# New order tables, a table of its own for the last batch, and router logits with the router columns as weights

## The edit

The router logits: before, a tile of tokens was the weights and the 8 router columns were streamed; now 8 router columns are the weights in each of four column groups, and 2 x 32 tokens are streamed. The logits then stand with experts on partitions, and VectorE transposes them in blocks of 32x32. All order tables are rewritten, and the last batch gets a table of its own, LAST.

```diff
 def bodies():
     yield -1, OPENING
     for b in range(B):
-        yield b, ORDER
+        yield b, ORDER if b < B - 1 else LAST
     yield B, CLOSING
...
                 elif kind == "RL":
                     jb_free(j)
-                    for i in range(2):
-                        pe.wait_ge(s["rt_done"], NT * t + 2 * n + i + 1)
-                        for k in range(NF):
-                            last = nc.tensor.matmul(jbs[j][:, i * E:(i + 1) * E], x2_t[:, i, k, :], rwc[:, k, :],
-                                                    start=(k == 0), stop=(k == NF - 1))
+                    pe.wait_ge(s["rt_done"], NT * t + 2 * n + 2)
+                    for k in range(NF):
+                        for i in range(HG):
+                            last = nc.tensor.matmul(jbs[j][i * HD:i * HD + E, 0:2 * HD], rwc[:, k, :],
+                                                    x2_t[:, :, k, i * HD:(i + 1) * HD], start=(k == 0), stop=(k == NF - 1))
                     last.then_inc(s["rl_mm"], 1)
...
                 elif kind == "RS":
-                    link = chain(s["rs_chain"], 6 * r)
-                    logits, cand = by_tile(jbs[j][:, 0:2 * E]), by_tile(jbs[j][:, 2 * E:4 * E])
+                    link = chain(s["rs_chain"], 7 * r)
+                    across = jbs[j][:, 2 * HD:4 * HD].rearrange("p (n e) -> p n e", e=HD)
+                    logits, cand = across[:, :, 0:E], across[:, :, E:2 * E]
                     dve.wait_ge(s["rl_mm"], r + 1)
+                    link(nc.vector.transpose(jbs[j][:, 2 * HD:4 * HD], jbs[j][:, 0:2 * HD]))
```

The tables, at the start of each engine's list (the rest is rewritten in the same manner; an item of a batch that does not exist is skipped, though it still takes its turn of the banks):

```diff
 ORDER = {
     "PE": [
-        "~OP0 ~OPb0 ~OPc0 ~OPd0 1M11 0S14 0S15 1M12 1M13 ~OP1 ~OPb1 ~OPc1 ~OPd1 1M14 1M15 V3 Vb3 Vc3 ~RT0 Vd3 1MT",
+        "~OP0 1M11 2Kd ~OPb0 ~OPc0 ~OPd0 1M12 0S15 ~OP1 ~RT0 1M13 ~OPb1 ~OPc1 V3 ~OPd1 Vb3 Vc3 1M14 Vd3 1M15 ~RT1 0P2 1MT",
...
 OPENING = {
     "PE": [
-        "^0K ^0Kb ^0Kc ^0Kd ^T4 ^T5 ^T6 ^T7 ^0Q ^0Qb ^0Qc ^0Qd ^0M0 ^0M1 ^0M2 ^0M3 ^0M4 ^0M5 ^0M6 ^1Q ^1Qb ^1Qc",
+        "^0K CS ^T4 ^0Kb ^0Kc ^0Kd ^T5 ^T6 ^T7 ^0Q ^0Qb ^0Qc ^0Qd ^0M0 ^0M1 ^0M2 ^0M3 ^0M4 ^0M5 ^1Q ^1Qb ^0M6 ^1Qc ^0M7",
...
 CLOSING = {
     "PE": [
-        "~OP0 ~OPb0 ~OPc0 ~OPd0 ~OP1 ~OPb1 ~OPc1 ~OPd1 ~OP2 ~OPb2 ~OPc2 ~OPd2 ~RT0 ~RT1 TO0 ~OP3 ~RT2 ~RL0 ~OPb3",
+        "~OP0 ~OPb0 ~OPc0 ~OPd0 ~OP1 ~OPb1 ~OPc1 ~OPd1 ~RT0 ~OP2 ~OPb2 ~OPc2 ~OPd2 ~OP3 TO0 ~RT1 ~OPb3 ~OPc3 ~OPd3 ~RL0",
```

More of the change, by code:

```diff
@@ L50 @@
     "SP": [
-        "~~RW2 ~DR1 ~~RW3 1SQ 1SK 2SQ ^DC0 2SK ^DC1 ^DC2 ^DC3 ~RW0 ~RW1 ~DR2 ~DR3 3SQ ^DX0 ^DX1 3SK ^DX2 ^DX3 DR0",
-        "^0SQ ^0SK",
+        "~~RW3 ^DC0 2SQ 2SK ^DC1 ^DC2 ~RW0 ^DC3 ~RW1 ~DR2 ~DR3 3SQ ^DX0 ^DX1 3SK ^DX2 ^DX3 ^0SQ ^0SK ^1SQ DR0 DR1 ^1SK",
+        "~RW2",
     ],
     "PE": [
[11 rows of a table removed]
[10 rows of a table added]
     ],
     "ACT": [
[6 rows of a table removed]
[5 rows of a table added]
     ],
     "DVE": [
[6 rows of a table removed]
[5 rows of a table added]
     ],
     "POOL": [
-        "~OP0 ~~LR1 ~2A4 ~2A5 ~3A0 ~3A1 ~3A2 ~3A3 ~3A4 ~3A5 0A0 0A1 0A2 0A3 0A4 ~OP1 ~LR0 0A5 1A0 ^C0 1A1 ^C1 ^C2",
-        "1A2 1A3 ~OP2 ^C3 ~OP3 1A4 1A5 ^LX0 ^LX1 2A0 2A1 ^LX2 ^LX3 2A2 2A3",
+        "LX3 ~2A2 ~2A3 ~2A4 ~2A5 ~3A0 ~3A1 ~3A2 ~3A3 ~3A4 ~3A5 ~OP0 0A0 0A1 ~OP1 0A2 0A3 0A4 ~LR0 0A5 1A0 ^C0 1A1 ^C1 ^C2",
+        "1A2 ~OP2 ~OP3 ^C3 1A3 1A4 1A5 ^LX0 ~LR1 ^LX1 2A0 2A1 ^LX2",
     ],
@@ L90 @@
     "SP": [
-        "^DC0 ^DC1 LW1 ^DC2 ^DC3 ^DX0 LW0 ^DX1 LC ^DX2 LW2 ^DX3 LW3 ~RW2 ^0SK ~RW3 ^0SQ",
+        "^DC0 ^DC1 ^DC2 LW1 ~RW2 ^DC3 ^DX0 LC LW0 ^DX1 ^DX2 ^DX3 LW2 ^0SK LW3 ~RW3 ^0SQ ^1SQ ^1SK",
     ],
     "PE": [
[5 rows of a table removed]
[4 rows of a table added]
     ],
     "ACT": [
[4 rows of a table removed]
[3 rows of a table added]
     ],
     "DVE": [
[3 rows of a table removed]
[3 rows of a table added]
     ],
     "POOL": [
-        "^C0 ^C1 ^C2 ^C3 ^LX0 ^LX1 ^LX2 ^LX3",
+        "^C0 ^C1 ^C2 ^C3 ^LX0 ^LX1 ^LX2",
+    ],
+}
+LAST = {
+    "SP": [
+        "^DC0 ~~RW3 2SQ ^DC1 ^DC2 ^DC3 ~DR2 2SK ~DR3 ^DX0 ^DX1 ~RW0 ^DX2 ^DX3 ~RW1 DR0 3SQ 3SK ^0SQ ^0SK",
+    ],
[11 rows of a table added]
+    ],
+    "ACT": [
[6 rows of a table added]
+    ],
+    "DVE": [
[6 rows of a table added]
+    ],
+    "POOL": [
+        "LX3 ^LX0 ~2A2 ~2A3 ~2A4 ~2A5 ~3A0 ~3A1 ^C0 ~3A2 ~3A3 ~3A4 ~3A5 ~OP0 ^LX1 0A0 0A1 ~OP1 ^C1 0A2 0A3 ^C2 ^C3 ~LR0",
+        "0A4 0A5 1A0 1A1 1A2 1A3 ~OP2 ^LX2 1A4 ~OP3 ^LX3 1A5 2A0 2A1 2A2 2A3",
     ],
@@ L117 @@
     "SP": [
-        "~DR1 ~~RW2 ~~RW3 ~DR2 W0 W1 W6 W2 W3 W4 W5 W7 ~DR3 EB ~RW0 ~RW1 ~RW2 ~RW3",
+        "W0 W1 W6 ~DR1 W2 W3 W4 ~~RW2 ~~RW3 ~DR2 W5 W7 ~DR3 EB ~RW0 ~RW1 ~RW2 ~RW3",
     ],
     "PE": [
[5 rows of a table removed]
[5 rows of a table added]
     ],
     "ACT": [
[4 rows of a table removed]
[4 rows of a table added]
     ],
     "DVE": [
[5 rows of a table removed]
[4 rows of a table added]
     ],
     "POOL": [
[5 rows of a table removed]
[5 rows of a table added]
     ],
```

## The computation

```python
xn = layernorm(x)
Q, K, V = xn @ Wq.T + bq, ctx @ Wk.T + bk, ctx @ Wv.T + bv        # 16 heads of 32
attn = softmax(Q K^T / sqrt(32)); heads = attn V
x = x + tanh(g_xattn) * (heads @ Wo.T + bo)
xt = layernorm(x).reshape(4096, 512)
logits = xt @ router_w + router_b                                 # router_w is 512 x 8
gate, idx = max(softmax(logits)), argmax(logits)
x = x + tanh(g_ffn) * gate * (xt @ expert_w[idx] + expert_b[idx])
```

## Baseline

| | before |
|---|---|
| median of 3 runs | 1176.91 us (1176.36 to 1187.41) |
| span of the profiled execution | 1199.1 us |
| TensorE (PE) busy | 1095.3 us, 91% |
| VectorE (DVE) busy | 746.3 us, 62% |
| ScalarE (ACT) busy | 559.9 us, 47% |
| GpSimd (POOL) busy | 664.4 us, 55% |
| chain that ended last | PE 67%, DVE 8%, issue 8%, POOL 8% |
| row maxima, VectorE, 128x1 from 128x512 | 512 of 682 ns |

### One profiled run, no edit

How to read it: one execution, slowest core, us unless ns; L and a number is a source line. 1 busy time by engine, 2 the same in 40 slices (tenths; PEclk the granted TensorE clock), 3 DMA queues, 4 the chain that set the end, 5 groups by cost and what they waited for, 6 DMA issues and landing times.

```text
span 1199.1 us, 19170 instructions
## 1 busy us (share of the span) xinstructions
PE 1095.3 (91%) x5464; PEld 710.4 (59%) x5464; DVE 746.3 (62%) x1668; ACT 559.9 (47%) x1016; POOL 664.4 (55%) x446
## 2 busy tenths in 40 slices
PE   2798999999999999999999999999999987787985
PEld 1554467556755675567556755675577535666764
DVE  6545556756666667665766586568556738686554
ACT  5136643564356435643564365445644455232331
POOL 3046644764476447744864386538643685454452
PEclk8799899989989999999999999999899887799998
DMA  6233233423332334233423342234322454343331
GB/s 224 70 85 98 74 77 81 111 74 90 82 107 74 96 80 113 73 90 80 120 70 87 80 134 63 80 81 133 85 57 55 106 196 165 132 150 124 118 123 43
DMA packets 70886, 119.40 MB, mean 100 GB/s; under 512 B 17854, under 2 KB 18878, under 8 KB 70656
## 3 DMA queue, kind: packets, MB, share of 16 engines
q1 hardware_dynamic: 62496, 98.96, 29.8%
q0 software_dynamic: 6240, 18.68, 5.0%
q10 hardware_dynamic: 2048, 0.53, 0.2%
HBM read 50.42 MB, written 18.66 MB: 58 GB/s over the span
## 4 chain that ended last, share of the span: by engine, by line
PE 67%; DVE 8%; issue 8%; POOL 8%; ACT 3%; DMA 2%; another core or an unknown queue 1%; DVEq 1%; ACTq 0%; SPq 0%; POOLq 0%
PE jb L503 9%; PE sc L483 9%; PE jb L460 9%; PE jb L461 9%; PE jb L462 9%; PE hb L493 8%; PE sc L665 5%; POOL psum_keys L1101 5%; PE jb L516 3%; PE jb L603 2%; DVE maxima L837 2%; POOL c_lo L1105 1%; PE hb L651 1%; PE jb L588 1%
## 5 line engine op out<-in xcount | busy, mean ns | idle before, releaser
L689 ACT ACTIVATE probs<-sc 128x512 f32<-128x512 f32 x512 | 283.0, 598 | 204.3 <-PE sc L483 156.9
L837 DVE TENSOR_REDUCE maxima<-jb 128x1 f32<-128x512 f32 x512 | 321.2, 682 | 89.1 <-PE jb L503 88.2
L1101 POOL TENSOR_TENSOR psum_keys<-psum_keys,probs 128x1024 f32<-128x1024 f32 x128 | 303.3, 2384 | 121.6 <-ACT probs L689 121.6
L1101 POOL TENSOR_TENSOR psum_keys<-probs 128x1024 f32<-128x1024 f32 x64 | 152.0, 2381 | 247.3 <-ACT probs L689 219.6
L503 PE MATMUL jb<-k_stack,q_stack 96*128 96x512 f32 x512 | 194.3, 442 | 17.6 <-DVE maxima L837 6.3
L483 PE MATMUL sc<-q_stack,k_stack 98*128 98x512 f32 x512 | 196.9, 446 | 4.6 <-ACT probs L689 4.6
L503 PEld LDWEIGHTS jb<-k_stack,q_stack 96*128 96x128 f32 x512 | 93.0, 192 | 127.7 <-issue 85.3
L493 PE MATMUL hb<-probs,values 128*32 128x512 f32 x1024 | 141.9, 632 | 5.3 <-ACT probs L689 5.2
L483 PEld LDWEIGHTS sc<-q_stack,k_stack 98*128 98x128 f32 x512 | 99.0, 198 | 78.5 <-ACT probs L689 44.0
L665 PE MATMUL sc<-e_hi,heads_hi 128*128 x156 | 67.3, 432 | 0.5 <-DVE heads_raw L1073 0.5
L460 PE MATMUL jb<-c_hi,wk_hi 128*128 128x512 f32 x128 | 53.9, 421 | 14.1 <-DVE wk_lo L886 14.0
(11 more groups left out here) (226 smaller groups left out, 1917.4 us busy)
## 6 DMA issues: line engine op xcount, KB each, us to landing
k_stack<-k_hi SPq DMA_DIRECT2D x256, 64.0 KB, 2.0
q_stack<-q_hi SPq DMA_DIRECT2D x256, 64.0 KB, 2.0
stage<-in_x SPq DMA_DIRECT2D x63, 256.0 KB, 3.0
stage<-in_ctx_t SPq DMA_DIRECT2D x32, 256.0 KB, 3.0
k_stack<-k_lo SPq DMA_DIRECT2D x128, 64.0 KB, 2.0
q_stack<-q_lo SPq DMA_DIRECT2D x128, 64.0 KB, 2.0
e_lo<-in_ew SPq DMA_DIRECT2D x8, 1024.0 KB, 14.1
rows<-row SPq DMA_DIRECT2D x30, 257.5 KB, 3.4
```

The lines of the kernel that those rows point to most:

```text
L689: nc.scalar.activation(probs[:, kt % 2, h, :], scs[(16 * g + n) % NSC][:], ACT.Exp, scale=SCALE)\
L837: nc.vector.tensor_reduce(maxima[g % 2][:, n:n + 1], jbs[j][:], AX.X, ALU.max).then_inc(s["mx_done"], 1)
L1101: nc.gpsimd.tensor_tensor(psum_keys[:, two, :], in0, probs[:, kt % 2, two, :], ALU.add)\
```

## Expected

The prediction took TensorE to bound the kernel where the router acts; from 1177 us it subtracted 17 us for the router step and 2 us for the tables, giving 1158 us, range 1140 to 1177.

## On the chip

Faster: a run takes 2.6% less time than it did.

| | before | after |
|---|---|---|
| median run, same call | 1181.16 us (1176.36 to 1187.41) | 1145.56 us (1145.0 to 1146.7) |
| span of the profiled execution | 1199.1 us | 1143.2 us |
| granted clock over the span | 0.948 | 0.968 |

The kernel after takes 0.9736 of the time before, 95% interval 0.9706 to 0.9766. This ratio compares fast runs alone; of the kernel before these are the two at 1176.36 and 1176.91 us. In two later calls the kernel before had medians of 1176.38 us (13 runs) and 1173.2 us (7 runs).

A forecast was written before the change was run, and what follows sets the result against it.

The forecast's parts named there:

- TensorE bounds the kernel, so its time comes off the end nearly whole: Between 50 and 840 us TensorE is busy 764.25 of 790 us; about 14 router steps there give 15 to 19 us.
- The step's size: Router step on TensorE: 0.6 to 0.9 us each instead of 1.95, saving 17 to 22 us over 16 steps.
- The tables net 2 us: New order tables gain only where TensorE idles, at opening, last batch and closing, and may lose elsewhere: 2 us net.
- The 19.1 us behind heads_lo in the closing: TensorE idle time in the closing, 19.1 us, counted among the places where the new tables could gain.
- The transpose: One added VectorE transpose a step, at most 11 us, hidden; closing's 4.9 us expert wait may grow half a microsecond.
- The other side: New tables open waits of 1 to 5 us per batch, over 30 in all: 1190 us; slower by over 1%, 0.10.
- router term: Saving at the kernel's end from the shorter router step on TensorE: 17 us in the sum.
- table term: Net gain from the rewritten order tables, where TensorE idles: 2 us in the sum.

## Looking back

### Why the time fell, and why the prediction held in range but not in its sum

The main cause of the fall is the order tables, and the router step comes second. With the tables alone the kernel took 1159.2 us against 1176.4, 17.2 us less; with the router step alone it took 1166.9, 9.4 us less; with both 1145.6, 31 us less.

**TensorE bounds the kernel, so its time comes off the end nearly whole: half right.** The step's size was right: 0.6 to 0.9 us was forecast, 0.66 us measured, 20.7 us saved in all. What comes off the end was put too high. The forecast was 15 to 19 us; with the old tables it was 9.4 us and with the new ones 13.6 us. One reason is a count: 14 of the 16 steps were taken to stand where TensorE is saturated, but between 50 and 840 us there are 11, and in batches 1 to 6 there are 12. In those batches, in the new order, the step's busy time fell by 14.6 us and 15.0 us came off, so there the argument held. The other four steps gave nothing in the new order: the stretch from batch 7 to the first expert product took 147.0 us with the old step and 147.1 us with the new. In the old order TensorE's idle time in batches 1 to 6 rose from 15.5 to 25.2 us, mostly waiting for ScalarE's exponentials (1.0 to 8.0 us). The longest of these waits was 1.5 us: TensorE, 98% busy, was that little behind the engine that feeds it.

The Trainium skill, page "TensorEngine Tiling (Array Packing)", section Key Properties, says that different tiles of the array can load weights and multiply in parallel. The trace agrees: 32 records of 219 ns median stand in 0.63 us, and eight value product records of 512 columns in the four groups take 1.06 us, while three score product records of 512 columns, which use the whole width, take 0.96 us.

**The granted clock, which the prediction did not have, can be a small part of the router's gain.** With the new tables and the old step, the granted clock fell to half right after four steps, 13.6 us in all; with the new step it did not fall between 121 and 850 us. If work at half clock loses half its time, that costs at most 6.8 us. With the new step done three times over, the step's busy time in batches 1 to 6 rose by 10.7 us and these batches by 10.5 us, with one fall of the clock; the old step's 14.6 us cost 15.0 us there. By this comparison an estimated 0.7 to 3.0 us are left for the clock. With one execution of each kernel, its share stays open.

The Trainium skill, page "TensorE: Matmul & The Clock Gate", section "What's actually happening", says that the array's clock is gated between two levels, 1.2 and 2.4 GHz, by how busy TensorE has been. The trace agrees on two levels, one half of the other: with the new tables and the old step the granted clock was 1.00 from 240 to 254 us and 0.50 from 255 to 258 us, and eight value product records took 1.06 us in the first stretch and 1.81 us across the fall. What this kernel shows besides is that the engine was busy all through the old step, 1.85 us with 8 streamed columns behind each load of 128 weight columns, and the clock fell all the same.

**The tables net 2 us: wrong, and this is the step that failed.** They bring 17 to 21 us. The prediction did name the places, the opening and the last batch, and saw 11, 13 and 19 us of idle time there, but it counted only a few of them, and held that the saturated stretch, where TensorE is 97% busy, could hardly give any and might lose a few. With the new router step in both kernels, the new tables reach batch 1 in 155.1 instead of 163.7 us, do batches 1 to 6 in 692.0 instead of 702.2 us, and the last batch in 147.1 instead of 150.6 us. Putting back one table at a time costs 7.5 us (opening), 11.5 us (last batch in the common order) and 7.6 us (closing). These don't add up to a share each, since each old table then stands between new partners. The 10.2 us in batches 1 to 6 are not idle time won. TensorE's stretches there, with the new router step in both, first the old tables and then the new:

```profile
163.70:865.90 702.20, 677.05 (x3783) 422.44 (x3782) 464.35 (x1100) 363.26 (x684) 428.35 (x264) 1.00 0.34 91
155.10:847.10 692.00, 665.09 (x3784) 423.22 (x3783) 462.50 (x1096) 363.96 (x683) 427.61 (x264) 1.00 0.35 92
```

For the same matmuls TensorE's busy time fell by 12.0 us, while its idle time rose from 25.2 to 26.9 us: the waits for exponentials shrank from 8.0 to 4.1 us, but others grew. With the old router step in both, busy time fell by 13.0 us and idle time rose by 6.7 us. Two falls of the clock that the old tables still had are at most 3.4 us of the 12.0. Busy time counts overlapping matmuls once, so the rest is probably a closer sequence of the matmuls; this is not shown, and which part of the new order does it stays open. So the busy share did not show the room that was there.

**The 19.1 us behind heads_lo in the closing were no prize.** They stood in one execution that was 22 us over its median; with the new router step and the old tables this wait was 7.8 us. The old closing took 148.7 and 148.1 us from the first expert product in two other executions, the new one 149.0 us. What the new closing gains, it gains ahead of that point: it starts the expert weights' loads some 30 us earlier, and with the old one put back TensorE idled for 10.4 us at one place behind ScalarE, which waited for these weights.

**The transpose: right.** It took 240 ns, 3.8 us in all. With the old tables the one wait of TensorE for the chosen expert grew from 4.9 to 5.4 us, as forecast. In the new closing that wait is gone.

**The other side, new waits of over 30 us from the new tables: did not come.** The largest new ones between 60 and 840 us are 4.7 us in total for the row maxima's transfer and 2.7 us for the low parts of the normalised input.

So the sum came to 1158 us by a router term some 3 to 8 us too large and a table term some 15 to 19 us too small; 1145.6 us lies inside 1140 to 1177, in its lower fifth. The range was wide enough for that; the sum behind it did not foresee where the time would come from.

### What to carry to other kernels

On an engine that was 98% busy, time removed was worth 0.45 to 0.66 of its size here: count how much of it stands in the saturated stretch, and look which wait stands just behind. A busy share near 100% does not say that a new order cannot gain there: here the busy time of the same matmuls fell by 12 us. Read the idle time of the ends, opening and last batch, as the worth of a new order, stage by stage between the same two pieces of work, and don't read it from an execution well over its median. When parts of a change are orders made for each other, undoing one measures the mismatch as well; run each part alone on the old kernel too.

### What was not expected of the hardware

The granted clock fell with no long idle gap of TensorE ahead of it (0.62 us at most in the five microseconds before the step where this was read). With the new tables this came after four of the 12 old router steps of batches 1 to 6 (1.85 us, 16 records of 8 columns behind 128x128 weight loads), and the clock was 0.59 on average over the 4 us behind. With the old tables it also fell some 15 us behind a router step, old or new, so the old step is not its only occasion.

The times of some kernels scatter more than those of others: 1168.9 to 1182.8 us for the kernel before (20 runs in the two later calls) and 1163.9 to 1174.6 us with the new step and the old tables (10 runs), against 1156.2 to 1160.1 us with the old step and the new tables (4 runs) and 1145.0 to 1146.7 us for the kernel after (4 runs of one call). Whether the falls of the clock make the scatter was not shown.
